# Moving value projections, query/key projections and the transposes of x within the TensorE and ScalarE order of two 64-wide attention stages

**Profile.** One profiled execution on the slowest core, in us unless ns is written; L12 is line 12 of the kernel. 1 busy time (PEld: TensorE's weight loads), 2 busy tenths in 40 slices (PEclk: granted clock), 3 DMA queues, 4 the chain that ended last, 5 costly groups with the idle time before them and its releaser, 6 DMA issues. The chain is left out here.

```text
span 3348.8 us, 78574 instructions
## 1 busy us (share of the span) xinstructions
PE 2769.4 (83%) x31778; PEld 1977.5 (59%) x31785; DVE 1937.7 (58%) x5109; ACT 1384.9 (41%) x3112; POOL 1326.9 (40%) x1389
## 2 busy tenths in 40 slices
PE   6982666776666899799899997798979999978985
PEld 3551333564443677566699985565447777755665
DVE  5997999035545344466554444465766565645665
ACT  3552565235333555344322222454134444435544
POOL 3542565144211111444333333454644343424545
PEclk9996677568677899899899998899899999988988
DMA  3000000210000000100000000000000000000000
GB/s 102 2 3 1 1 1 1 64 48 1 1 7 18 16 2 2 40 3 3 8 1 1 1 1 1 17 2 27 17 5 2 2 2 2 2 8 2 3 1 26
DMA packets 24453, 37.29 MB, mean 11 GB/s; under 512 B 568, under 2 KB 21184, under 8 KB 23232
## 3 DMA queue, kind: packets, MB, share of 16 engines
q1 hardware_dynamic: 24096, 32.30, 3.0%
HBM read 30.07 MB, written 2.23 MB: 10 GB/s over the span
## 5 line engine op out<-in xcount | busy, mean ns | idle before, releaser
L1193 POOL TENSOR_TENSOR L_attn__qk<-L_attn__turned 128x512 f32<-128x512 f32 x128 | 161.5, 1273 | 314.6 <-DVE L_attn__turned L1304 314.6
L4250 PE MATMUL psum<-L_ffn__e_hT,weights 128*128 128x256 f32 x1024 | 244.6, 382 | 0.0
L777 DVE TENSOR_REDUCE L_xattn__nm<-psum 128x8 bf16<-128x1024 f32 x128 | 156.4, 1225 | 149.5 <-PE psum L970 143.3
L1304 DVE TENSOR_TENSOR L_attn__turned<-psum,weights 128x1024 f32<-128x1024 f32 x128 | 153.5, 1219 | 106.2 <-PE psum L1411 103.3
L4250 PEld LDWEIGHTS psum<-L_ffn__e_hT,weights 128*128 128x128 f32 x1024 | 186.7, 192 | 20.5
L4104 DVE TENSOR_TENSOR L_ffn__e_a<-L_ffn__e_sg,psum 128x512 f32<-128x512 f32 x128 | 88.0, 688 | 176.3 <-ACT L_ffn__e_sg L4096 176.3
L4096 ACT ACTIVATE L_ffn__e_sg<-psum 128x512 f32<-128x512 f32 x128 | 76.4, 597 | 258.7 <-PE psum L4250 258.7
L717 ACT ACTIVATE L_xattn__pT<-psum 128x1024 f32<-128x1024 f32 x128 | 124.0, 1021 | 58.7 <-PE psum L998 58.7
L4263 PEld LDWEIGHTS psum<-weights,L_ffn__e_a 128*128 128x128 f32 x1024 | 134.3, 191 | 7.3 <-DVE L_ffn__e_a L4104 0.7
L1411 PE MATMUL psum<-L_attn__xT,weights 128*128 128x256 f32 x512 | 136.2, 399 | 2.0 <-DVE L_attn__turned L1304 1.3
L4263 PE MATMUL psum<-weights,L_ffn__e_a 128*128 128x128 f32 x1024 | 135.0, 275 | 0.5 <-DVE L_ffn__e_a L4104 0.5
(11 more groups left out here) (669 smaller groups left out, 7657.9 us busy)
## 6 DMA issues: line engine op xcount, KB each, us to landing
L_xattn__toeplitz<-s4d_kernel SPq DMA_DIRECT2D x8, 1024.0 KB, 5.6
weights<-pack SPq DMA_DIRECT2D x1, 3328.0 KB, 11.0
weights<-pack SPq DMA_DIRECT2D x1, 3140.0 KB, 10.3
weights<-pack SPq DMA_DIRECT2D x1, 2370.0 KB, 9.0
out_dram<-X SPq DMA_DIRECT2D x1, 2048.0 KB, 8.7
weights<-pack SPq DMA_DIRECT2D x1, 1732.5 KB, 10.5
ctxT<-ctxT_in SPq DMA_DIRECT2D x1, 1536.0 KB, 22.0
weights<-pack SPq DMA_DIRECT2D x1, 1376.0 KB, 5.5
```

Source lines behind the costliest of these rows:

```text
L777: nc.vector.tensor_reduce(nm[:, n % 2, :].rearrange("p (g c) -> p g c", g=4)[:, 2 * u:2 * u + 2, 0:4], scores[u].rearrange("p g (i q) -> p ...
L1193: nc.gpsimd.tensor_tensor(qk[:, p % 2, u], turned[:, g % 2, :, 0:2 * P], turned[:, g % 2, :, 2 * P:4 * P], ALU.add).then_inc(qk_sb, 1)
L1304: nc.vector.tensor_tensor(turned[:, g % 2], proj[u % 2].unsqueeze(1).to_broadcast([P, 2, 4 * P]), k.w(name + "rope").rearrange("p (t q) -> ...
L4250: last = nc.tensor.matmul(bank[g % 2][:, 256 * c:256 * c + 256], k.w(name + w)[:, o:o + P], hT, start=True, stop=True)
```

**Old kernel.**

| quantity | value |
|---|---|
| median of three runs | 3344.85 us (3343.51 to 3350.59) |
| profiled execution's own time | 3350.59 us |
| its span | 3348.8 us |
| TensorE busy | 2769.4 us (83%) |
| VectorE busy | 1937.7 us (58%) |
| ScalarE busy | 1384.9 us (41%) |
| GpSimd busy | 1326.9 us (40%) |
| cross stage, 1130 to 1360 us: PE, DVE, ACT, POOL busy | 229.41, 99.14, 130.07, 43.64 us |
| rope stage, 2550 to 2950 us: PE, DVE, ACT, POOL busy | 391.25, 241.80, 171.09, 152.84 us |
| granted clock of TensorE in both stretches | 1.00 |

**Computes.**

```python
    qkv = jnp.einsum('bse,ef->bsf', x, W_qkv)
    qkv = qkv.reshape(batch, seq_len, 3, NUM_HEADS, HEAD_DIM)
    q, k, v = (qkv[:, :, 0], qkv[:, :, 1], qkv[:, :, 2])
    q = rotary_embedding(q, seq_len, HEAD_DIM)
    k = rotary_embedding(k, seq_len, HEAD_DIM)
    scores = jnp.einsum('bqhd,bkhd->bhqk', q, k) * scale
    scores = jnp.where(mask, scores, NEG_INF)
    weights = jax.nn.softmax(scores, axis=-1)
    out = jnp.einsum('bhqk,bkhd->bqhd', weights, v)
    out = out.reshape(batch, seq_len, NUM_HEADS * HEAD_DIM)
    return jnp.einsum('bsf,fe->bse', out, W_out)
...
x = _layernorm(x + _L3_attn_ref(x, L3_attn_W_qkv, L3_attn_W_out), axis=-1)
```

**Patch.** In the rope stage three things move. In even steps the projection of piece 4 goes from before the rough scores of the next step to after the output projection. In odd steps value projection 1 goes from before the rough scores to after the output projection, and the transposes of x (`turn_x`) go from before the output projection to after all four value projections. ScalarE's order follows: the transposed x is evicted after all four value pieces instead of between the second and the third. In the cross stage the transposes of x go from before the output projection of the previous step to after it. No operation is added or removed, and no semaphore wait is changed.

```diff
--- before.py
+++ after.py
@@ -1287,12 +1287,10 @@
                     for u in range(first + 2, first + 4 if p < LAST else 0):
                         cast(p + 1, u)
                     if n % 2 == 1 and p < LAST:
-                        evict_v(p + 1, 0)
-                        evict_v(p + 1, 1)
+                        for i in range(4):
+                            evict_v(p + 1, i)
                         if p + 2 <= LAST:
                             evict_x(p + 2)
-                        evict_v(p + 1, 2)
-                        evict_v(p + 1, 3)
 
             @block.vector
             def _(dve):
@@ -1532,10 +1530,10 @@
                         spread(n)
                         if more:
                             project(p + 1, 3)
-                            project(p + 1, 4)
                         score_roughly(n + 1)
                         project_out(n)
                         if more:
+                            project(p + 1, 4)
                             project(p + 1, 5)
                     else:
                         if more:
@@ -1546,14 +1544,13 @@
                         spread(n)
                         if more:
                             project_v(p + 1, 0)
-                            project_v(p + 1, 1)
                             score_roughly(n + 1)
+                        project_out(n)
+                        if more:
+                            for i in range(1, 4):
+                                project_v(p + 1, i)
                         if p + 2 <= LAST:
                             turn_x(p + 2)
-                        project_out(n)
-                        if more:
-                            project_v(p + 1, 2)
-                            project_v(p + 1, 3)
 
 
 def attention64_cross(k, stage, name, scale=D64 ** -0.5):
@@ -1890,10 +1887,10 @@
                     spread(n)
                     if more and n % 2 == 0:
                         project(p + 1, 3)
+                    if n >= 1:
+                        project_out(n - 1)
                     if n % 2 == 1 and p + 2 <= LAST:
                         turn_x(p + 2)
-                    if n >= 1:
-                        project_out(n - 1)
                 project_out(NB - 1)
```

**Outcome.** The kernel now needs 1.4% more time.

| | before | after |
|---|---|---|
| median | 3344.18 us | 3392.94 us |
| ratio, 95% interval | | 1.0143 [1.0126, 1.016] |
| profiled execution's own time | 3350.59 us | 3384.0 us |
| its span | 3348.8 us | 3382.2 us |
| TensorE busy over the span | 2769.4 us | 2764.0 us |

The change made the kernel 48.8 us slower. The work is the same, 31778 matmuls in both, and TensorE is busy for nearly the same time in all; in the two stages it now idles where it did not.

What follows compares the result with a forecast made beforehand. The prediction took TensorE to bound the kernel in both stages. Its terms, 14 + 27 + 10 = 51 us on 3344.85 us, little of it absorbed, gave 3394 us, between 3376 and 3410, with a 0.95 chance of slower.

Steps and rivals of the forecast that it cites:

- TensorE bounds the two stages: Cross and rope stages: TensorE busy 229.4 of 230.0 us and 391.3 of 400.0 us, so waits gained or lost decide.
- the rough scores (`score_roughly`) wait for an event which does not depend on the projection in front: Rope stage: rough scores already wait 0.3 us and start when they did; taking a 0.95 us projection away lengthens the wait.
- the moved projections fill nothing where they land: Rope stage, before exact scores: maxima end before the old score start, so no hole; even steps +0.9 us, 15 times, 14 us.
- A hidden stall of TensorE on the maxima: Before each exact score: moved projections fill a stall for nothing, giving about 3336 us; chance of faster 0.03.
- the late turn, the transposes of x, costs another 0.9 us in odd steps: Rope stage, odd steps: exact score waits for late transposed x; +1.9 us in all, 14 or 15 times, 27 us.
- the cross stage loses 10 us: Cross stage: turn to score takes about 0.92 us where the turn fills some 0.2 us; +0.7 us, 14 times, 10 us.
- nothing is given back later: After both stages' losses: little of the 51 us can be absorbed, as the waits that follow hang on TensorE itself.
- three terms, 14, 27 and 10 us: Losses forecast for rope even steps (14 us), rope odd steps (27 us) and cross stage (10 us), summing to 51 us.

**Why the prediction was right.**

The kernel became 48.8 us slower, 3392.94 us against the 3394 us forecast. The main cause is that TensorE, which bounds both stages, lost filler work, matmuls that ran while it waited for other engines, from in front of such waits, and got it back at places where it had no hole. Nothing was added: TensorE is busy 2764.0 us in all, as against 2769.4 us before. But the 400 us from 2550 to 2950 us of the rope stage hold 363.76 us of TensorE work instead of 391.25.

**That TensorE bounds the two stages, and that its waits decide.** This held. The rope stage grew by 39.5 us and the cross stage by 8.9 us, 48.4 us together, where the medians differ by 48.8 us.

**That the rough scores (`score_roughly`) wait for an event which does not depend on the projection in front.** This held. Their waits grew from 0.3 us to 1.2 us (on the last cast on ScalarE) and 1.1 us (on the weighted output on VectorE), while a projection takes 0.95 us. When both early value projections were taken from that place, the wait was 2.2 us: the rough scores start when they are released, whatever stands in front. TensorE takes its matmuls in the order in which the program gives them, so it cannot fetch later work into such a wait. By the Trainium skill, "TensorE: Matmul & The Clock Gate", Part 2, "Step-by-step: what each phase is for", matmuls stay in program order and only weight loads are pulled ahead; the trace agrees, with 1.16 us of idle matmul time in front of the rough scores while value projection 1, which the kernel before ran in just that place, stood behind them.

**That the moved projections fill nothing where they land.** This held. The prediction read that VectorE ends the maxima, for which the exact scores (`score`) wait, before TensorE got to these scores in the kernel before: 3.4 us after the rough scores start, as against 3.8 us in even steps and 4.8 us in odd ones. With the even-step projection alone moved, the stage took 12.9 us more from the rough scores of step 1 to those of step 31, where 14 us were forecast; with value projection 1 alone moved, 14.3 us more. A hidden stall of TensorE on the maxima, which the prediction named as the strongest way to end not slower, would have left both near zero.

**That the late turn, the transposes of x, costs another 0.9 us in odd steps.** This held in mechanism and size. The exact scores wait for the transposed x, which ScalarE now evicts behind the last value piece; they started 0.05 us after x. From rough to exact score it took 6.62 us instead of 4.79, +1.83 us where 1.9 were forecast. With the turn alone moved late, the stage took 12.0 us more from step 1 to step 31, and the wait on x was 0.7 us each. Evicting x one place earlier in ScalarE's order alone would bring little: the turn started at 2719.96 us, an eviction began 0.48 us after the turn in the kernel before, and this one began at 2720.66 us, so an estimate from these three is 0.2 us a step. This was not tried.

**That the cross stage loses 10 us.** The mechanism was right and the size slightly over. Before, x was evicted 0.05 us before the score that needs it, with the output projection as cover. Without the cover the step from the spread to the score took 2.74 us instead of 2.12, +0.62 us where 0.7 was forecast, and the stage took 8.9 us more; with this turn alone moved, 9.0 us. The trip from the turn to the score was 0.86 us, where the prediction took 0.92 us from the rope stage.

**That nothing is given back later.** The prediction held that the waits that follow hang on TensorE themselves. The even steps lost 0.86 us and the odd ones 1.82 us; 15 times the one, 14 times the other and one odd step without a turn at 0.95 us make 39.3 us, and 39.2 us were measured from step 1 to step 31. So no slack absorbed any of it. The parts add up as well: moved one at a time they cost 12.9, 14.3 and 12.0 us, 39.3 us together.

That the forecast is only 1 us off owes something to luck. Its three terms, 14, 27 and 10 us, each came out a little smaller (12.9, 26.3 and 8.9 us, 48 us together), and their sum of 51 us would give 3396 us; the forecast took some 2 us off for slack that the runs do not show.

**What to carry to other kernels.**

In a stage where one in-order engine is busy nearly all the time, the order of independent work counts: filler belongs in front of an instruction that another engine must release. Each piece of 0.95 us taken from there cost 0.86 to 0.96 us here, since the wait was already open, though only by 0.3 us. Before moving an instruction that starts a round trip (a transpose that ScalarE evicts and TensorE then needs), write down when its result is used and what covers the trip. In the cross stage 0.05 us lay between x and the score before the change, and the same 0.05 us lies there now that the score waits for x; there was no slack, and an eviction 0.62 us later moved the score by 0.62 us. And price a move by following the queue of the other engine too: in the rope stage the transposed x stood behind the last value piece there.

**What the runs showed of the hardware.**

The half-speed clock came back after a wait of 2.2 us, in the middle of a stage that otherwise ran at a granted clock of 1.00. With both early value projections of the odd steps moved behind the output projection, TensorE had that wait in front of the rough scores once in 35 to 37 us, and in six of 15 times the output projection behind it ran at the lower of the two clock levels, 1.2 GHz instead of 2.4 GHz: 3.25 to 3.56 us for 16 matmuls instead of 1.95 us. In the other nine it did not, with the same wait. What TensorE did just before does not tell two such cases apart. In the 4 us up to the rough scores it was busy 1.76 us, at a granted clock of 1.00, both ahead of a slow output projection (first line) and ahead of a fast one (second line). Why only six fell is open:

```profile
2707.00:2711.00 4.00, 1.76 (x19) 1.16 (x18) 3.08 (x4) 2.12 (x4) 1.27 (x1) 1.00 0.00 0
2743.55:2747.55 4.00, 1.76 (x19) 1.16 (x18) 3.07 (x4) 2.12 (x4) 1.26 (x1) 1.00 0.00 0
```

By the Trainium skill, "TensorE: Matmul & The Clock Gate", Part 1, "What's actually happening", the clock is set by how busy TensorE has been recently, and an idle engine gets the lower of two levels; the trace agrees as to the levels, with a granted clock of 0.53 over the slow projection and 1.00 over the fast one. Waits of 1.2 us in the same place, in the changed kernel, left the granted clock at 1.00. So a wait that is doubled can cost more than double: with one value projection moved the stage took 14.3 us more from step 1 to step 31, with two 36.9 us more, of which six slow projections are 9.8 us.

The last pair of the rope stage, which has no projections left as filler, has such a place in the kernel before too: behind a wait of 2.18 us the output projection took 3.18 us, at a granted clock of 0.63. TensorE had waited 1.19 and 1.08 us in the 9 us before that as well, so the one wait is not singled out there.

```profile
2982.76 0.44 PE L1427 MATMUL psum<-L_attn__masks,ident_bf 32*32 32x512 bf16 x16 [2.18 <-DVE L_attn__oT L1329]
...
2984.10 3.18 PE L1508 MATMUL psum<-weights,L_attn__oT 128*128 128x128 f32 x16
```
